# A fused attention and expert block: the order of the first copies and of one weight load

## The chip, the cores and the metric

The kernel runs on the 8 NeuronCores of one Trainium2 chip. Every core runs the same program on its own 2 of the 16 batch items; nothing is exchanged between cores. The metric is the device time in microseconds of the slowest core. A core has TensorE (PE) for matmuls, VectorE (DVE), ScalarE (ACT) and GpSimd (POOL) for elementwise work, and SyncE (SP), which here issues every DMA.

## The reference

For each batch item, 256 tokens attend to 1601 context rows with 16 query heads over 4 key-value heads, and then pass a block of 8 experts with the best 2 kept. Cut to what matters:

```python
xn = layernorm(x)                                  # 256 x 128 per item
Q = rope(xn @ Wq); K = rope(ctx @ Wk); V = ctx @ Wv  # 16, 4 and 4 heads of 64
scores = Q @ K.T * D ** -0.5 + rel_pos_bias[:, abs(i - j)]
scores = where(mask, scores, -1e9)
x = x + tanh(g_xattn) * (softmax(scores) @ V) @ Wo
x = x + tanh(g_ffn) * experts(layernorm(x))        # gelu MLPs, top 2 of 8
```

All of it is float32. The kernel reaches that accuracy with float16 matmuls by splitting a value into a high and a low half.

## The kernel before

A core has 2 batch items of 4 key-value heads, so 8 units (`UNITS`), one key-value head with its 4 query heads each. Two units make a pair (`PAIRS`, 4 of them), since two heads of 64 fill 128 partitions. The engines have programs of their own, written out by hand in order (`sp`, `pool`, `act`, `pe`, `dve`), and wait for each other on semaphores. An engine executes its program in order, so an instruction that waits holds all behind it.

**Preparation of a pair.** `prep_round` on PE multiplies context (rounds 0 to 6, keys) or normalised tokens (rounds 7 to 10, queries) by split weights; DVE multiplies by the rotary tables, POOL adds (`rope_sum`, L420). ACT then makes the high half in float16 (`key_high` L524, `query_high` L531) and POOL the low half (`key_low` L444, `query_low` L451). The weights of the queries come in two halves, `wq_f[:, 0]` for the pairs 0 and 2, and `wq_f[:, 1]` for the pairs 1 and 3. The first half is loaded at L340 and split at the beginning. The second is loaded at L355; ACT scales it in place (L627) and rounds it to the high half (L629, signals `wq_hi`), POOL subtracts for the low half (L470, signals `wq1_lo`). Its first reader is query round 7 of pair 1, on PE in step 5 of unit 0.

**Copies.** High and low halves are copied by DMA from SBUF to SBUF into the layouts that the score matmuls read. K1 and Q1 (the first copies, 64 rows of high halves, with a mask row and a row of maxima) serve the maxima and one of two score matmuls; K2 and Q2 (the second copies, high and low halves stacked) serve the other one. `keys_high` (L289 first, L291 second), `queries_high` (L304, L306), `keys_low` (L297) and `queries_low` (L312) issue them on SP; the high ones wait for `k_hi` and `q_hi`. A copy of keys has 200 KB, one of queries 128 KB, and each step issues two.

**Values.** `values` on PE multiplies the context by the value weights, 7 rounds for an item, alternating between the PSUM banks `mp` and `op`; `values_out` on ACT (L536) copies each round out and frees its bank. Four rounds (`V_AHEAD`) stand ahead of the first maxima, the other three between them, after every 8 chunks.

**Maxima.** For softmax, `chunk` (PE L734, DVE L1045 and L1048) computes each unit's scores once in 32 pieces, and DVE takes their maxima, with the bias window WB added where it applies. `turn_maxima`, `maxima_out` and the DMA `max_row` (L316) put the result as a row into Q1. Unit 0's 32 chunks run alone, ahead of everything else; the chunks of later units run beside the unit before them. `chunk(0, 0)` waits on PE for the K1 and Q1 copies and the mask rows, and on DVE for the bias window, which SP loads at L273.

**Units.** For each of 13 key tiles PE computes two score matmuls (L758 with K1 and Q1, L763 with K2 and Q2), DVE adds the bias near the diagonal (L1070), ACT takes the exponential (L554), PE multiplies by V (L781), POOL sums for the denominator (L437). The later stages (output projection, expert MLPs) are as they are in both kernels.

The order that the change touches is the one on SP behind the mask rows (L352 to L362) and the one on ACT behind `query_high(0)` (L625 to L632).

Of the kernel before, what the change touches and what calls it, by code (L numbers as in the profile page):

```python
# [58 lines left out]
VROUNDS = (KT + 1) // 2  # L59
# [41 lines left out]
def rows(t):  # L101

    return min(128, S2 - t * 128)
# [16 lines left out]
def flamingo_block(nc, x, ctxT, mask, g_x, g_f, wq, wk, wv, wo2, bias_f, bias_far, gateT, w1, b1T, w2, b2,  # L120
# [8 lines left out]
    with ctx:  # L129
# [6 lines left out]
        def sem(name):  # L136
            return ctx.enter_context(nc.semaphore(name))
# [81 lines left out]
        wq_f = stage[:, :, :].rearrange("p a c -> p (a c)")[:, 0:H // 2 * PW]\  # L219
# [10 lines left out]
        op, mp = bank["op"], bank["mp"]  # L230
# [16 lines left out]
        s = {n: sem(n) for n in names}  # L247
# [8 lines left out]
        def _(sp):  # L256
# [20 lines left out]
            def mask_rows(q):  # L277
                b, e = q // 2, 2 * (q % 2)
                if q >= 2:
                    sp.wait_ge(s["st_ps"], KT * (2 * q - 2))  # L280
                for g in (e, e + 1):
                    sp.dma_start(K1[MROW:MROW + 1, g, 0:S2], mask_dram[b:b + 1, :]).then_inc(s["row_in"], 16)

            def keys_high(q):

                e = 2 * (q % 2)
                sp.wait_ge(s["k_hi"], 2 * q + 2)
                for i in range(2):
                    sp.dma_start(K1[0:D, e + i, 0:S2], khp[i * D:(i + 1) * D, 0:S2]).then_inc(s["k1_in"], 16)  # L289
                for i in range(2):  # L290
                    sp.dma_start(K2[0:D, e + i, 0:S2], khp[i * D:(i + 1) * D, 0:S2]).then_inc(s["k2_in"], 16)  # L291

            def keys_low(q):
                e = 2 * (q % 2)
                sp.wait_ge(s["k_lo"], 2 * q + 2)
                for i in range(2):
                    sp.dma_start(K2[D:2 * D, e + i, 0:S2], klp[i * D:(i + 1) * D, 0:S2]).then_inc(s["k2_in"], 16)  # L297

            def queries_high(q):

                e = 2 * (q % 2)
                sp.wait_ge(s["q_hi"], q + 1)
                for i in range(2):
                    sp.dma_start(Q1[0:D, e + i, :], qhp[i * D:(i + 1) * D, :]).then_inc(s["q1_in"], 16)  # L304
                for i in range(2):
                    sp.dma_start(Q2[D:2 * D, e + i, :], qhp[i * D:(i + 1) * D, :]).then_inc(s["q2_in"], 16)  # L306

            def queries_low(q):
                e = 2 * (q % 2)
                sp.wait_ge(s["q_lo"], q + 1)  # L310
                for i in range(2):
                    sp.dma_start(Q2[0:D, e + i, :], qlp[i * D:(i + 1) * D, :]).then_inc(s["q2_in"], 16)  # L312
# [39 lines left out]
            sp.wait_ge(s["init_pool"], 2)  # L352
            mask_rows(0)
            mask_rows(1)
            sp.dma_start(wq_f[:, 1], wq[:, 1]).then_inc(s["wq1_in"], 16)  # L355
            keys_high(0)
            queries_high(0)
            keys_low(0)
            queries_low(0)
            for dst, src in ((wo_sb[:, :, :], wo2), (gate_sb[:, :], gateT), (b1_sb[:, :], b1T), (b2_sb[:, :], b2)):  # L360
                sp.dma_start(dst, src).then_inc(s["const_in"], 16)
            bias_window(1)  # L362
# [3 lines left out]
            for u in range(UNITS):  # L366
                q = u // 2 + 1
                if u == 0:
                    keys_high(q)
                    bias_window(u + 2)  # L370
                    max_row(u + 1)
                    queries_high(q)
                    keys_low(q)
                    queries_low(q)
                elif u % 2 == 0 and q < PAIRS:
                    mask_rows(q)
                    keys_high(q)
                    bias_window(u + 2)
                    keys_low(q)
                    queries_high(q)  # L380
                    max_row(u + 1)
                    queries_low(q)
                else:
                    if u + 2 < UNITS:
                        bias_window(u + 2)
                    if u + 1 < UNITS:
                        max_row(u + 1)
                for k in W_AFTER.get(u, ()):
                    weight_chunk(k)
# [108 lines left out]
        def _(act):  # L498
# [19 lines left out]
            def key_high(q, h):  # L518
                k0, n, done = KHALVES[h]
                act.wait_ge(s["rope_add"], ROUNDS * q + done)  # L520
                if h == 0 and q:
                    act.wait_ge(s["k1_in"], 32 * q)
                    act.wait_ge(s["k2_in"], 64 * q)
                act.activation(khp[:, k0:k0 + n], kr[:, k0:k0 + n], ACT.Copy).then_inc(s["k_hi"], 1)  # L524

            def query_high(q):
                act.wait_ge(s["rope_add"], ROUNDS * (q + 1))
                if q:
                    act.wait_ge(s["q1_in"], 32 * q)
                    act.wait_ge(s["q2_in"], 64 * q)  # L530
                act.activation(qhp[:, :], qr[:, :], ACT.Copy).then_inc(s["q_hi"], 1)  # L531

            def values_out(b, v, bk):
                act.wait_ge(s["v_ps"], VROUNDS * b + v + 1)
                n, r = (2, 128) if 2 * v + 1 < KT else (1, rows(2 * v))
                act.activation(V[0:r, b, 2 * v:2 * v + n, :],  # L536
                               bank[bk][0:r, 0:n * HKV * D].rearrange("p (t c) -> p t c", t=n), ACT.Copy,
                               scale=1.0 / SW).then_inc(s["v_sb"], 1)

            def exp(u, t):  # L540
                n, r = KT * u + t, rows(t)
                if t < NEAR:
                    act.wait_ge(s["bias_done"], (NEAR + 1) * u + t + 2)
                else:
                    act.wait_ge(s["st_ps"], n + 1)
                if n >= ERING:

                    act.wait_ge(s["pv_ps"], n - ERING + 1)
                    ou, ot = divmod(n - ERING, KT)
                    if ou == UNITS - 1 and ot in DVE_SUMS:  # L550
                        act.wait_ge(s["sum_dve"], max(DVE_SUMS.index(ot), 1))
                    else:
                        act.wait_ge(s["sum_up"], (KT - 1) * ou + pool_sums(ou, max(ot, 1)))
                act.activation(E[0:r, n % ERING, :], stp[n % 2][0:r, :], ACT.Exp).then_inc(s["e_up"], 1)  # L554
# [68 lines left out]
            weight_high(wv_hl[:, 0], wv_f, "wv_in", "wv_hi")  # L623
            key_high(0, 1)
            query_high(0)  # L625
            act.wait_ge(s["wq1_in"], 16)
            act.activation(wq_f[:, 1], wq_f[:, 1], ACT.Copy, scale=SW).then_inc(s["wq1_up"], 1)  # L627
            act.wait_ge(s["wq1_up"], 1)
            act.activation(wq_hl[:, 0, 1], wq_f[:, 1], ACT.Copy).then_inc(s["wq_hi"], 1)  # L629
            for v in range(VROUNDS):  # L630
                values_out(0, v, ("mp", "op")[v % 2])
            exp(0, 0)  # L632
            for u in range(UNITS):
                for t in range(KT):
# [8 lines left out]
                    if (u, t) in HIGHS:  # L643
                        q, h = HIGHS[u, t]
# [773 lines left out]
```

## Time and profile before

| | us |
|---|---|
| median of 3 runs | 439.16 (438.05 to 476.22) |
| the profiled execution | 437.9 |
| its span on the slowest core, core 1 | 436.1 |
| spans of the 8 cores | 428.5 to 436.1 |
| PE busy | 383.0 (88%) |
| DVE busy | 326.6 (75%) |
| POOL busy | 302.5 (69%) |
| ACT busy | 192.0 (44%) |

The span is the time from a core's first instruction to its last; the profiled execution's own time also holds what lies around it, 1.8 us. Busy shares are averages over stages: TensorE is busy for 88% of the span, and the chain of work that ended last goes through it for 63%. In the first 40 us TensorE has an idle stretch, which shows as a single digit in the profile's slices.

### The profile page before, as it was taken

The page shows a single profiled execution, that of the slowest core. Times are in us where ns is not written, and L with a number is a line of the kernel's source. Part 1 is how long each engine was busy: PE and PEld are TensorE (multiplying, and loading weights), DVE is VectorE, ACT ScalarE, POOL GpSimd, SP SyncE. Part 2 cuts the span into 40 slices and gives each one's busy share as a digit, 9 for nine tenths or more (in the row PEclk, how much of TensorE's full clock was granted, in tenths as well). Part 3 has the DMA queues.
Part 4 walks back from the last instruction along what each step waited for, and adds up shares of the span by engine and source line. Part 5 has one row for each costly group of instructions (what it writes and reads, how often), then busy time and mean ns, then how long its engine had stood idle before and what let it go on. Part 6 is the DMA issues. An engine that isn't in the chain of part 4 may idle for free.

```text
span 436.1 us, 6314 instructions; the slowest of 8 cores (428.5 to 436.1 us)
## 1 busy us (share of the span) xinstructions
PE 383.0 (88%) x2144; PEld 168.9 (39%) x2144; DVE 326.6 (75%) x783; ACT 192.0 (44%) x265; POOL 302.5 (69%) x166
## 2 busy tenths in 40 slices
PE   0845879999999999999999999996998889888795
PEld 0533233332334233433433332231223223577684
DVE  4852979878686877468876858778778667599996
ACT  4324105345532634452344246353434575676451
POOL 8392018987998797587869887993897582255564
PEclk9995879999999999999999999997999898999999
DMA  6999500424400360213025132403000211000000
GB/s 158 291 191 234 152 0 2 123 97 113 144 2 1 79 180 20 56 37 108 0 61 165 35 83 105 129 0 96 2 0 13 85 49 49 2 0 2 2 15 12
DMA packets 13687, 31.53 MB, mean 72 GB/s; under 512 B 2084, under 2 KB 3374, under 8 KB 13656
## 3 DMA queue, kind: packets, MB, share of 16 engines
q1 hardware_dynamic: 13656, 31.14, 26.8%
q8 instruction: 17, 0.28, 0.3%
q14 instruction: 14, 0.11, 0.1%
HBM read 22.72 MB, written 0.33 MB: 53 GB/s over the span
## 4 chain that ended last, share of the span: by engine, by line
PE 63%; DVE 20%; issue 3%; ACT 3%; DVEq 0%; POOL 0%; ACTq 0%
PE op L781 21%; PE st L758 10%; PE pa L734 10%; PE st L763 9%; DVE arena L1214 5%; PE mp L687 3%; DVE arena L1124 2%; DVE pm L1048 2%; PE mp L797 2%; DVE junk L1045 2%; DVE X L1233 2%; PE mp L688 2%; PE mp L689 2%; PE mp L808 1%; DVE st L1070 1%
## 5 line engine op out<-in xcount | busy, mean ns | idle before, releaser
L437 POOL TENSOR_TENSOR esum<-esum,E 128x1024 f32<-128x1024 f32 (+1 forms) x83 | 196.2, 2364 | 31.6 <-ACT E L554 24.4
L554 ACT ACTIVATE E<-st 128x1024 f32<-128x1024 f32 (+1 forms) x104 | 106.4, 1023 | 174.4 <-PE st L763 93.0
L781 PE MATMUL op<-E,V 128*64 128x512 f32 (+1 forms) x416 | 113.4, 629 | 0.0
L758 PE MATMUL st<-Q,K 66*128 66x512 f16 (+1 forms) x208 | 78.4, 388 | 8.4 <-ACT E L554 8.4
L1048 DVE TENSOR_REDUCE pm<-pa 128x1 f32<-128x481 f32 x112 | 70.4, 652 | 18.5 <-PE pa L734 18.2
L763 PE MATMUL st<-Q,K 128*128 128x512 f16 (+1 forms) x208 | 79.0, 386 | 0.0
L734 PE MATMUL pa<-K,Q 65*128 65x320 f16 x224 | 76.2, 341 | 0.6 <-issue 0.3
L1045 DVE CUSTOM_DVE_ANT_0 junk<-pa,WB 128x320 f32<-128x320 f32 x112 | 54.2, 490 | 19.5 <-PE pa L734 14.3
L1070 DVE SCALAR_TENSOR_TENSOR st<-WB,anyb,st 128x512 f32<-128x512 f32 (+1 forms) x48 | 47.9, 1016 | 12.1 <-PE st L758 9.6
L734 PEld LDWEIGHTS pa<-K,Q 65*128 65x128 f16 x224 | 21.8, 98 | 68.1 <-DVE pm L1045 37.3
L493 POOL TENSOR_TENSOR arena<-arena 128x320 f16<-128x320 f32 x32 | 29.9, 936 | 23.7 <-DVE arena L1214 22.2
L758 PEld LDWEIGHTS st<-Q,K 66*128 66x128 f16 (+1 forms) x208 | 20.8, 100 | 48.2 <-ACT E L554 25.3
L432 POOL TENSOR_TENSOR esum<-E 128x1024 f32<-128x1024 f32 x8 | 18.9, 2357 | 26.0 <-ACT E L554 26.0
L781 PEld LDWEIGHTS op<-E,V 128*64 128x64 f32 (+1 forms) x416 | 21.5, 137 | 32.7 <-issue 25.6
L607 ACT ACTIVATE arena<-st,b_sb 128x256 f32<-128x256 f32 x64 | 24.8, 478 | 17.7 <-POOL arena L493 17.6
L420 POOL TENSOR_TENSOR arena<-arena 128x256 f32<-128x256 f32 (+1 forms) x14 | 11.4, 836 | 29.9 <-DVE arena L1013 29.9
L875 PE MATMUL pa<-arena 128*128 128x128 f16 x128 | 22.4, 220 | 9.2 <-DVE X L1233 7.4
L763 PEld LDWEIGHTS st<-Q,K 128*128 128x128 f16 (+1 forms) x208 | 20.3, 100 | 25.1 <-issue 6.3
L1124 DVE SCALAR_TENSOR_TENSOR arena<-stage,arena 128x512 f16<-128x512 f32 x16 | 24.4, 1552 | 4.7 <-ACT arena L595 4.7
L687 PE MATMUL mp<-arena 128*128 128x256 f16 (+2 forms) x56 | 15.2, 277 | 11.6 <-ACT V L536 8.7
L1214 DVE CAST arena<-arena 128x512 f16<-128x512 f32 x32 | 23.2, 726 | 1.5 <-ACT arena L607 1.4
L877 PE MATMUL pa<-arena 128*128 128x128 f16 x128 | 22.4, 219 | 0.0
(163 smaller groups left out, 562.2 us busy)
## 6 DMA issues: line engine op xcount, KB each, us to landing
WB<-bias_rel SPq DMA_DIRECT2D x8, 1536.0 KB, 8.8
K<-arena SPq DMA_DIRECT2D x24, 200.1 KB, 4.7
stage<-in_w SPq DMA_DIRECT2D x8, 512.0 KB, 4.3
Q<-arena SPq DMA_DIRECT2D x24, 128.0 KB, 2.4
arena<-in_ctxT SPq DMA_DIRECT2D x2, 512.0 KB, 9.5
arena<-in_rope_k SPq DMA_DIRECT2D x2, 512.0 KB, 9.0
stage<-in_wq SPq DMA_DIRECT2D x2, 512.0 KB, 12.1
arena<-in_ctxT SPq DMA_DIRECT2D x2, 288.5 KB, 11.6
```

The costliest lines, as they stand in the source:

```text
L437: pool.tensor_tensor(acc[0:r], acc[0:r], E[0:r, n % ERING, :], ALU.add).then_inc(s["sum_up"], 1)
L493: pool.tensor_tensor(hid_l[n % 2][:, c], hid[n % 2][:, c], hid_h[n % 2][:, c], ALU.subtract)\
L554: act.activation(E[0:r, n % ERING, :], stp[n % 2][0:r, :], ACT.Exp).then_inc(s["e_up"], 1)
L734: pe.matmul(bank[bk][:, 0:n], Q1[0:MROW + 1, g, hq * 128:(hq + 1) * 128], K1[0:MROW + 1, g, k0:k0 + n], start=True, stop=True).then_inc(s[ ...
L758: last = pe.matmul(o, K1[0:XROW + 1, g, k], Q1[0:XROW + 1, g, cols], start=first, stop=not first)
L763: last = pe.matmul(o, K2[:, g, k], Q2[:, g, cols], start=first, stop=not first)
L781: last = pe.matmul(op[hf * D:hf * D + D, :], V[0:r, b, t, g * D:(g + 1) * D], E[0:r, n % ERING, hf * 512:hf * 512 + 512], start=(t == 0), ...
L1045: dve.tensor_tensor_reduce(junk[:, i % 2, 0:n], src, WB[v % 2][:, j, a:a + n], 1.0, -3.0e38, ALU.add, ALU.max, pm[:, hq, c:c + 1]).then_in ...
L1048: dve.tensor_reduce(pm[:, hq, c:c + 1], src, AX.X, ALU.max).then_inc(s["pa_max"], 1)
L1070: dve.scalar_tensor_tensor(p3, WB[u % 2][:, j0:j0 + nj, t * 128:t * 128 + w], anyb[:, b:b + 1], p3, ALU.mult, ALU.add).then_inc(s["bias_do ...
L1124: dve.scalar_tensor_tensor(W_l[:, c], stage[:, k % 2, c0:c0 + FC // 2], SW, W_h[:, c], ALU.mult, ALU.subtract)\
L1214: dve.tensor_copy(hid_h[n % 2][:, c], hid[n % 2][:, c]).then_inc(s["hid_hi"], 1)
```

## The change

Two steps move; no instruction is added, removed or altered. On SP, `keys_high` and `queries_high` of pair 0 are cut into a first and a second part, and both first parts (K1, Q1) are issued ahead of both second parts (K2, Q2); the load of the second half of the query weights goes from in front of them to behind all the copies of pair 0. On ACT, the split of that half goes from in front of the 7 `values_out` of item 0 to behind them. The later pairs keep their order: for them `keys_high` and `queries_high` call both parts in turn.

```diff
-            def keys_high(q):
+            def keys_first(q):
                 e = 2 * (q % 2)
                 sp.wait_ge(s["k_hi"], 2 * q + 2)
                 for i in range(2):
                     sp.dma_start(K1[0:D, e + i, 0:S2], khp[i * D:(i + 1) * D, 0:S2]).then_inc(s["k1_in"], 16)
+
+            def keys_second(q):
+                e = 2 * (q % 2)
                 for i in range(2):
                     sp.dma_start(K2[0:D, e + i, 0:S2], khp[i * D:(i + 1) * D, 0:S2]).then_inc(s["k2_in"], 16)
+
+            def keys_high(q):
+                keys_first(q)
+                keys_second(q)
...
             mask_rows(0)
             mask_rows(1)
-            sp.dma_start(wq_f[:, 1], wq[:, 1]).then_inc(s["wq1_in"], 16)
-            keys_high(0)
-            queries_high(0)
+            keys_first(0)
+            queries_first(0)
+            keys_second(0)
+            queries_second(0)
             keys_low(0)
             queries_low(0)
+            sp.dma_start(wq_f[:, 1], wq[:, 1]).then_inc(s["wq1_in"], 16)
...
             query_high(0)
+            for v in range(VROUNDS):
+                values_out(0, v, ("mp", "op")[v % 2])
             act.wait_ge(s["wq1_in"], 16)
             act.activation(wq_f[:, 1], wq_f[:, 1], ACT.Copy, scale=SW).then_inc(s["wq1_up"], 1)
             act.wait_ge(s["wq1_up"], 1)
             act.activation(wq_hl[:, 0, 1], wq_f[:, 1], ACT.Copy).then_inc(s["wq_hi"], 1)
-            for v in range(VROUNDS):
-                values_out(0, v, ("mp", "op")[v % 2])
             exp(0, 0)
```

`queries_high` is cut in the same way as `keys_high`, into `queries_first` (which waits for `q_hi`) and `queries_second`.

## Rows read from the trace of the kernel before

**Rows 1.** All cores: span from first to last instruction, granted TensorE clock.
```profile
core 0: 435.4 us, clock 0.945
core 1: 436.1 us, clock 0.961
...
core 7: 428.5 us, clock 0.960
```

**Rows 2.** Timeline, core 1, TensorE: start, us, line, operation, [idle before <-releaser].
```profile
28.76 0.27 PE L689 MATMUL op<-arena 128*128 128x256 f16 x1
37.77 0.39 PE L687 MATMUL mp<-arena 128*128 128x256 f16 x1 [8.73 <-ACT V L536]
...
40.30 1.81 PE L734 MATMUL st<-K,Q 65*128 65x320 f16 x5
```

**Rows 3.** Timeline, core 7, TensorE, the first chunk.
```profile
32.90 1.81 PE L734 MATMUL st<-K,Q 65*128 65x320 f16 x5
```

**Rows 4.** Timeline, core 0, TensorE, the first chunk.
```profile
37.19 1.76 PE L734 MATMUL st<-K,Q 65*128 65x320 f16 x5 [0.44 <-DMA Q<-arena]
```

**Rows 5.** Timeline, core 1, ScalarE, from the query copy to the first exponential.
```profile
28.08 1.06 ACT L531 ACTIVATE arena<-arena 128x1024 f16<-128x1024 f32 x1 [2.90 <-POOL arena L420]
35.08 1.06 ACT L627 ACTIVATE stage<-stage 128x1024 f32<-128x1024 f32 x1 [5.94 <-DMA stage<-in_wq]
...
37.13 0.58 ACT L536 ACTIVATE V<-mp 128x512 f32<-128x512 f32 x1
...
50.58 0.38 ACT L536 ACTIVATE V<-mp 65x256 f32<-65x256 f32 x1 [3.08 <-PE mp L689]
63.36 1.02 ACT L554 ACTIVATE E<-st 128x1024 f32<-128x1024 f32 x1 [12.41 <-DVE st L1070]
```

**Rows 6.** Timeline, core 1, SP's queue: when each DMA is issued.
```profile
19.88 0.36 SPq L355 DMA_DIRECT2D stage<-in_wq  x1
...
35.07 0.58 SPq L361 DMA_DIRECT2D wo_sb<-in_wo  x1
...
58.28 0.73 SPq L316 DMA_DIRECT2D Q<-mT  x1
```

**Rows 7.** Line 273, core 1, first bias window: first and last issue, issue to landing.
```profile
L273 SPq DMA_DIRECT2D WB<-bias_rel x1: 382/382/382, 17.7 to 17.7; - x1
...
DMA to landing us min/median/max: 13.6/13.6/13.6
```

**Rows 8.** Line 289, core 1, the two K1 copies of pair 0.
```profile
L289 SPq DMA_DIRECT2D K<-arena x2: 568/572/577, 25.2 to 25.8; - x2
...
DMA to landing us min/median/max: 5.4/8.2/10.9
```

**Rows 9.** Line 304, core 1, the two Q1 copies of pair 0.
```profile
L304 SPq DMA_DIRECT2D Q<-arena x2: 462/522/582, 29.2 to 29.7; - x2
...
DMA to landing us min/median/max: 5.7/7.9/10.1
```

**Rows 10.** Line 304, core 1, the two Q1 copies of pair 1, quiet queue.
```profile
L304 SPq DMA_DIRECT2D Q<-arena x2: 557/570/584, 97.8 to 98.4; - x2
...
DMA to landing us min/median/max: 2.4/2.4/2.4
```

**Rows 11.** Line 304, core 0, the two Q1 copies of pair 0.
```profile
L304 SPq DMA_DIRECT2D Q<-arena x2: 462/530/597, 29.6 to 30.1; - x2
...
DMA to landing us min/median/max: 5.9/6.4/6.9
```

**Rows 12.** Timeline, core 1, VectorE, the first chunk.
```profile
40.96 0.49 DVE L1045 CUSTOM_DVE_ANT_0 junk<-st,WB 128x320 f32<-128x320 f32 x1 [12.62 <-PE st L734]
```

**Rows 13.** Timeline, core 1, POOL, the first sum of pair 1.
```profile
60.04 0.73 POOL L420 TENSOR_TENSOR arena<-arena 128x256 f32<-128x256 f32 x1 [20.61 <-DVE arena L1013]
```

**Rows 14.** Windows, core 1: us; busy per engine; granted clock, DMA share, GB/s.
```profile
34.00:44.00 10.00, 6.23 (x27) 3.71 (x27) 2.66 (x9) 4.85 (x7) 2.13 (x1) 0.53 1.05 248
...
50.00:60.00 10.00, 8.08 (x27) 3.12 (x26) 8.36 (x25) 0.38 (x1) 0.00 (x0) 0.51 0.01 4
```

More of the change, by code:

```diff
@@ L297, in keys_low, with queries_first @@
                     sp.dma_start(K2[D:2 * D, e + i, 0:S2], klp[i * D:(i + 1) * D, 0:S2]).then_inc(s["k2_in"], 16)
-            def queries_high(q):
+            def queries_first(q):
                 e = 2 * (q % 2)
@@ L304, in queries_high, with queries_second @@
                     sp.dma_start(Q1[0:D, e + i, :], qhp[i * D:(i + 1) * D, :]).then_inc(s["q1_in"], 16)
+            def queries_second(q):
+                e = 2 * (q % 2)
                 for i in range(2):
                     sp.dma_start(Q2[D:2 * D, e + i, :], qhp[i * D:(i + 1) * D, :]).then_inc(s["q2_in"], 16)
+            def queries_high(q):
+                queries_first(q)
+                queries_second(q)
             def queries_low(q):
```

## The prediction

> **What bounds the kernel now.** Start with the cores, because the metric is the slowest one. Core 1 ends last at 436.1 us, core 0 at 435.4, core 7 first at 428.5 [rows 1]: 7.6 us apart on the same program. Then look where each core begins the first maxima: the first matmul of `chunk(0, 0)` starts at 40.30 us on core 1 [rows 2], 32.90 on core 7 [rows 3] and 37.19 on core 0 [rows 4]. From there to the end take 395.8, 395.6 and 398.2 us. So nearly all of the spread is made ahead of that matmul, and what moves it moves the end one for one; what the 2.4 us of core 0 are is the TensorE clock's history, a spread that I keep as a bound.
>
> What holds that matmul? In core 1's timeline of TensorE the two first rounds of values end at 28.76 + 0.27 = 29.03 us, then TensorE stands idle for 8.73 us until ScalarE has emptied a bank of values [rows 2]. ScalarE's timeline says why: it finishes the first queries' high half at 28.08 + 1.06 = 29.14, waits 5.94 us for the load of the second half of the query weights, which lands at 35.08, spends 2 x 1.06 us on it, and only at 37.13 copies out the first values [rows 5]. That load was issued at 19.88 [rows 6], so it was 15.2 us on its way: it stood behind the bias window, which was issued at 17.7 and landed at 17.7 + 13.6 = 31.3 [rows 7].
>
> The second gate is hidden behind the first on core 1 and open on core 0: the first copies (K1, Q1) that `chunk` waits for. K1's two copies, issued at 25.2 and 25.8, land up to 10.9 us after issue, at 36.7 at the latest [rows 8]. Q1's, issued at 29.2 and 29.7, land up to 10.1 us later, at 39.8 at the latest [rows 9], against 2.4 us for the same copies of the next pair, on a quiet queue [rows 10]. On core 0 Q1 lands at 30.1 + 6.9 = 37.0 [rows 11], and its chunk at 37.19 does wait for it, 0.44 us [rows 4]. VectorE is no gate: it has been idle for 12.62 us when the first chunk reaches it at 40.96 [rows 12].
>
> **The change, part by part.** (a) ScalarE: the wait and both halves of the split leave the path. At 29.14 it goes straight to `values_out(0, 0)`, 0.58 us [rows 5], so TensorE's third round can start at about 29.8. Two rounds are twelve matmuls and took 40.30 - 37.77 = 2.5 us here [rows 2], so TensorE is free at 32.3 at the latest instead of 40.3. This alone would be 8 us, and it isn't the sum, because K1 and Q1 are late next.
>
> (b) The order on SP. K1's issue stays where it is (it waits for `k_hi`), and so does Q1's: 29.2 and 29.7, since SP waits for `q_hi` at 29.14 both before and after. What changes is what lies ahead of Q1 in the queue: the 512 KB of the weight load and the 400 KB of K2's high copies. Their time on core 1, in its last arrivals: weight load 35.08 - 31.3 = 3.8 us [rows 5, 7]; from K1's last arrival to Q1's, 39.8 - 36.7 = 3.1 us pass for K2 and Q1 together, of which K2 has 400 of 656 KB, 1.9 us [rows 8, 9]. Without these 5.7 us Q1 lands at 34.1. Bounds: 29.7 + 2.4 = 32.1 if the queue is quiet [rows 9, 10], 39.8 if order makes no difference. I take 34.1, as both removed pieces have their own duration in rows. Core 0: 37.0 - 5.7 = 31.3 would lie under its own floor of 30.1 + 2.4 = 32.5 [rows 10, 11], so 32.5. With the 0.2 us from landing to matmul that core 0 shows (37.0 to 37.19), the first chunk starts at 34.3 on core 1 and 32.7 on core 0. TensorE's own readiness (32.3) and the bias window (31.3) lie under both.
>
> (c) What is moved past what. K2's high copies go out behind Q1's at about 30.3, not behind K1's at 26.4 [rows 8, 9]; Q2, K2's and Q2's low copies keep about their places. Their first readers are the first scores, which the first exponential reads at 63.36 [rows 5], 23 us after the first chunk: no cost. The weight load goes out at about 35.1, where the first constant goes now [rows 6], and constants, second bias window and second context each go one issue (0.36 us [rows 6]) later. Queue time is not lost except in the hole while SP waits for `q_hi`; all transfers end at about 50 us now (the share of the DMA engines is 0.01 from 50 to 60 [rows 14]), and the hole, at most the 2.4 us of Q1's quiet copies [rows 10], may make that 52. The row of maxima is issued at 58.28 now [rows 6], at about 52.3 then: it may meet the tail of the queue. Bounds 0 to 1.5 us; I take 0, as TensorE computes three rounds of the next pair meanwhile, eighteen matmuls or 3.8 us at the 0.21 us apiece of the twelve above.
>
> (d) The split, now behind the last values. They are copied out at 50.58 + 0.38 = 50.96 now, some 45 then, and the load, 35.1 plus the queue, is there by then: it takes Q2's last place, and nothing of the queue lives past 50. ScalarE's 2.1 us end near 47; its next work is the first exponential, at 63.36 now [rows 5], 57.4 then: 10 us of cover. POOL's subtraction follows by 49, and its next sum, at 60.04 now after 20.61 us of idleness [rows 13], is due at about 54: 5 us of cover. The half weights themselves are read in the sixth step of the first unit, later still. So nothing is charged; without the cover it would be up to 2.1 us on ScalarE and as much on POOL.
>
> **Sum.** Core 1: 34.3 + 395.8 = 430.1 us, 6.0 less. Core 0: 32.7 + 398.2 = 430.9, 4.5 less. The slowest core goes from 436.1 to 430.9, 5.2 us. The profiled execution took 437.9 us, so 432.7 on its scale. That execution is 1.3 us under the median of the runs (439.16) and 0.15 under the lowest (438.05); I add 0.7, half-way between. Forecast: 432.7 + 0.7 = 433.4 us.
>
> A weighing on TensorE's clock. Core 1's granted clock is 0.53 in 34 to 44 us, nearly all of it the lower of the two levels, after the idle stretch; and 0.51 in 50 to 60 [rows 14]. The gap left ahead of the first chunk is some 2 us, for 8.73, so the stage may run at the upper level: the twelve matmuls would gain half of 2.5 us, which Q1's landing hides, and the eighteen half of 3.8, of which I give 1 us to the path, an estimate, as VectorE has work of its own there: 432.4 us. I don't take it, since the clock is low again in 50 to 60 after TensorE had been at work for 10 us. The Trainium skill (TensorE: Matmul & The Clock Gate, section HAM oscillation — how this bites in real kernels) says that a gap in TensorE's work sends the clock down and the next burst starts cold. By that rule the gap that remains may still do so, and 433.4 stands; without it 432.4. Core 0's tail, 398.2 against 395.6, is what the clock can cost on the other side.
>
> **The rivals.** *The order makes no difference.* Q1's copies move SBUF to SBUF, and one lagging engine of the 16 may set its landing whatever stands ahead: K1's own two copies, 0.6 us apart in issue, land 5.4 and 10.9 us after it [rows 8]. Then core 0 stays at 37.0, and the time at 437 to 438.6. Against it: the same copies take 2.4 us on a quiet queue [rows 10].
>
> *Half of it is given back.* The hole in the queue shifts the tail, the row of maxima lands behind the second context, and a core's tail goes from 395.8 to 398.2 by the clock: 430.1 + 2.4 = 432.5 us on core 1, or 430.9 + 1.5 = 432.4 on core 0: 435 in all.
>
> *The clock helps.* The shorter gap keeps the upper level through the first maxima and the rounds behind them: 1 us less, 432.4, and if core 0's tail falls to 395.6 as well, core 1 sets the end at 430.1 - 1, which is 431.6. For it speaks core 7, which starts at 32.90 and has the shortest tail; against it its tail is only 0.2 us shorter than core 1's.
>
> *The weight load becomes the wait: slower.* It now stands last, and ScalarE waits for it ahead of the first exponential, with POOL's subtraction and its next sums behind that. It costs something when it lands later than 57.4 - 2.1 = 55.3 us, and the kernel ends later than before when it lands after 63.36 - 2.1 = 61.2; over 2% slower needs 70. The time is the landing plus 2.1 us, plus what follows 63.36 now. Against it, all of the queue is empty at 50 today and the load isn't last: constants, bias window and context stand behind it. The Trainium skill (DMA: Bandwidth & Descriptors, section Rules for kernel authors) advises to issue a DMA early and to wait for its semaphore late; the change issues this one 15 us later than it could be. By that rule it would be the loser; the trace has 10 us between its probable landing and the point where it costs.
>
> **How the numbers follow.** Forecast 60%, no difference 10%, half given back 14%, the clock helps 12%, slower by the load 4%. The likeliest gives 433.4 us; its own bounds are 432.6 (both cores with a tail of 395.8) and 435 (core 1 with one of 398.2). The range reaches down to the helped clock with a quiet queue, 32.7 + 395.6 - 1 = 427.3 on the slowest core, which gives 429.8, and up to the unchanged order, 438.6. About 2% (8.8 us, under 430.4) is what a measurement of this kernel can tell from no change: faster by more than that needs the helped clock and the quiet queue together, 7%; slower by more than that 4%; within it 89%.
>
> **What would show it.** On ScalarE, `values_out` starts right behind the query copy at about 29 us with no wait on the weight load; TensorE's 8.73 us are gone; Q1's landing falls from 10.1 us after issue to 3 to 5; the first chunk waits for Q1, at 32.5 to 34.5; VectorE's wait for it is about 6 us, not 12.62; the load's split stands between the last values and the first exponential without a wait. I am wrong if Q1 lands past 36, if the first chunk waits for something else (K1, the bias window), if TensorE waits ahead of the first scores for the row of maxima, or if the tail behind the first chunk leaves 395.6 to 398.2.

## The result, and the profile after

| | before | changed |
|---|---|---|
| median | 438.61 us (437.98 to 476.22, 4 runs) | 433.13 us (432.09 to 433.8, 4 runs) |
| ratio | 1 | 0.9878, 95% interval 0.9848 to 0.9907 |
| slowest span of the profiled execution | 436.1 us, core 1 | 432.0 us, core 2 |

The change makes the kernel 1.2% faster, 5.3 us by the ratio. The 95% interval lies below 1, and the gain is within the 2% that the prediction held likely. The forecast was 433.4 us. The medians here and below count every run, while the ratios leave out those in which one die was disturbed as a whole, 476.22 in the first column among them.

All cores: span, granted TensorE clock; beside [rows 1].

```profile
core 0: 427.4 us, clock 0.960
core 1: 429.1 us, clock 0.968
core 2: 432.0 us, clock 0.953
core 3: 426.5 us, clock 0.968
...
core 7: 429.8 us, clock 0.956
```

Every core that was late is earlier, and the last one is another core. (Core 7, the earliest before, is 1.3 us later.) The last core's timeline of TensorE, beside [rows 2, 4] (start, us, line, operation, [idle before <-releaser]):

```profile
31.09 0.28 PE L705 MATMUL mp<-arena 128*128 128x256 f16 x1 [0.65 <-ACT V L554]
...
33.68 0.84 PE L752 MATMUL st<-K,Q 65*128 65x320 f16 x4 [1.11 <-DMA Q<-arena]
```

The wait for ScalarE is 0.65 us where it was 8.73, and the first chunk now waits for Q1 by name. ScalarE of the same core, beside [rows 5]:

```profile
29.49 1.06 ACT L549 ACTIVATE arena<-arena 128x1024 f16<-128x1024 f32 x1 [2.91 <-POOL arena L438]
30.45 0.58 ACT L554 ACTIVATE V<-mp 128x512 f32<-128x512 f32 x1
...
43.65 0.38 ACT L554 ACTIVATE V<-mp 65x256 f32<-65x256 f32 x1 [3.43 <-PE mp L707]
44.74 1.06 ACT L647 ACTIVATE stage<-stage 128x1024 f32<-128x1024 f32 x1 [0.71 <-DMA stage<-in_wq]
...
56.63 1.02 ACT L572 ACTIVATE E<-st 128x1024 f32<-128x1024 f32 x1 [9.75 <-DVE st L1088]
```

The values follow the query copy at once. The split of the late load stands between the last values and the first exponential, waits 0.71 us for its load, and has 9.75 us of idleness behind it. Last, Q1's copies, core 2, beside [rows 9, 10]:

```profile
L312 SPq DMA_DIRECT2D Q<-arena x2: 462/530/598, 30.6 to 31.1; - x2
...
DMA to landing us min/median/max: 2.2/2.3/2.4
```

They take 2.2 to 2.4 us, as on a quiet queue [rows 10], although K2's copies are issued right behind them. The Trainium skill (DMA: Bandwidth & Descriptors, section Queues, rings and completion order) says that each DMA engine takes a queue's descriptors in ring order. The trace agrees on this core: what is issued behind Q1 does not delay it.

### The profile page after: what moved, and what is told of

The parts are those of the page before. It is cut to its first block, busy times and chain, and to the rows that moved or that the text cites. A ratio compares the mean times of both kernels' runs of the same rounds, so it can differ in the third digit from the quotient of the medians.

```text
span 432.0 us, 6314 instructions; the slowest of 8 cores (426.5 to 432.0 us)
## 1 busy us (share of the span) xinstructions
PE 384.3 (89%) x2144; PEld 167.4 (39%) x2144; DVE 326.0 (75%) x783; ACT 192.1 (44%) x265; POOL 301.0 (70%) x166
## 4 chain that ended last, share of the span: by engine, by line
PE 65%; DVE 22%; issue 4%; DMA 3%; ACT 3%; SPq 1%; POOL 1%; DVEq 0%; ACTq 0%
PE op L799 22%; PE st L776 11%; PE pa L752 10%; PE st L781 10%; DVE arena L1232 5%; PE mp L705 3%; DVE arena L1142 2%; DVE pm L1066 2%; DMA ident<-in_ident 2%; DVE junk L1063 2%; PE mp L815 2%; DVE X L1251 2%; PE mp L706 2%; PE mp L707 2%; DVE st L1088 2%
## 5 line engine op out<-in xcount | busy, mean ns | idle before, releaser
L776 PE MATMUL st<-Q,K 66*128 66x512 f16 (+1 forms) x208 | 79.8, 394 | 8.2 <-ACT E L572 8.2
L781 PE MATMUL st<-Q,K 128*128 128x512 f16 (+1 forms) x208 | 80.5, 393 | 0.0
L511 POOL TENSOR_TENSOR arena<-arena 128x320 f16<-128x320 f32 x32 | 30.0, 936 | 23.7 <-DVE arena L1232 22.2
L893 PE MATMUL pa<-arena 128*128 128x128 f16 x128 | 22.4, 220 | 9.2 <-DVE X L1251 7.4
L895 PE MATMUL pa<-arena 128*128 128x128 f16 x128 | 22.4, 219 | 0.0
L894 PE MATMUL pa<-arena 128*128 128x128 f16 x128 | 22.4, 219 | 0.0
L438 POOL TENSOR_TENSOR arena<-arena 128x256 f32<-128x256 f32 (+1 forms) x14 | 9.9, 725 | 16.4 <-DVE arena L1031 16.4
```

Source lines behind the costliest of these rows:

```text
L511: pool.tensor_tensor(hid_l[n % 2][:, c], hid[n % 2][:, c], hid_h[n % 2][:, c], ALU.subtract)\
L776: last = pe.matmul(o, K1[0:XROW + 1, g, k], Q1[0:XROW + 1, g, cols], start=first, stop=not first)
L781: last = pe.matmul(o, K2[:, g, k], Q2[:, g, cols], start=first, stop=not first)
```

## The experiments

Ratios are to the kernel before, run on the same chip. The diffs are shortened to the steps that move.

| kernel | median, us | ratio | 95% interval |
|---|---|---|---|
| changed | 433.13 | 0.9878 | 0.9848 to 0.9907 |
| ScalarE's step alone | 437.9 | 1.0018 | 0.9994 to 1.0042 |
| SP's step alone | 448.6 | 1.0245 | 1.0207 to 1.0284 |
| changed, weight load early | 436.42 | 0.9959 | 0.9936 to 0.9981 |
| changed, copies in the old order | 433.99 | 0.992 | 0.989 to 0.9949 |
| changed, row of maxima ahead of the context | 433.48 | 0.9899 | 0.9864 to 0.9934 |
| changed, weight load last | 433.3 | 0.9904 | 0.9871 to 0.9937 |
| changed, identity early | 432.51 | 0.988 | 0.9845 to 0.9916 |
| the row, the identity and semaphores | 432.89 | 0.9891 | 0.9863 to 0.9919 |
| the same, first query weights later on VectorE | 433.94 | 0.9904 | 0.9875 to 0.9932 |
| changed, again | 434.36 | 0.9886 | 0.985 to 0.9922 |

### ScalarE's step alone

```diff
 (kernel before, ScalarE)
             query_high(0)
+            values_out(0, v, ...) for the 7 rounds
             wait for wq1_in; split
-            values_out(0, v, ...) for the 7 rounds
```

> The kernel before, with only the step on ScalarE moved: the split of the second half of the query weights behind the seven value copies; SP's order as before. Theory (two gates in series: ScalarE's wait, and behind it Q1's landing, which the queue's order sets): the 8.7 us gap of TensorE goes, but Q1 still lands at 36 to 40 us, so the first chunk starts at 36 to 40 us and waits for the Q1 copy by name; time 437 to 438.6, no more than 1 us under the kernel before. Rival (ScalarE's wait is the only gate and the order of the copies is idle): first chunk at 31 to 33 us, 431 to 433.

No gain at all: 1.0018. TensorE's timeline on the slowest core, 5, shows where the 8.73 us went:

```profile
37.42 1.76 PE L734 MATMUL st<-K,Q 65*128 65x320 f16 x5 [6.49 <-DMA Q<-arena]
```

The wait has changed its name. TensorE does its value rounds early and then waits 6.49 us for Q1, whose copies land at 29.4 + 7.7 = 37.1, as late as ever:

```profile
L304 SPq DMA_DIRECT2D Q<-arena x2: 462/522/582, 28.9 to 29.4; - x2
...
DMA to landing us min/median/max: 6.4/7.0/7.7
```

The rival, that ScalarE's wait is the only gate, falls. The kernel before shows it too when all its cores are read: on five of the eight (0, 2, 4, 5 and 6) the first chunk already waited for Q1 by name, 0.44 to 1.56 us, behind ScalarE's wait. The longest of them, on core 6:

```profile
36.94 1.76 PE L734 MATMUL st<-K,Q 65*128 65x320 f16 x5 [1.56 <-DMA Q<-arena]
```

### SP's step alone

```diff
 (changed kernel, ScalarE)
             query_high(0)
-            values_out(0, v, ...) for the 7 rounds
             wait for wq1_in; split
+            values_out(0, v, ...) for the 7 rounds
```

> The changed kernel with ScalarE's order as before: first copies ahead and the weight load behind all copies on SP, but the split stays in front of the value copies. Theory: ScalarE waits for the load where it now lands, 38 to 44 us, then 2.1 us of split, 0.6 us of value copy and 2.5 us for two rounds of values, so the first chunk starts 5.2 us behind the landing, at 44 to 49 us: 6 to 9 us slower than the kernel before, 444 to 448. Rival (the order of the copies is the whole gain and ScalarE's order is idle): 433.

Slower by 2.45%, 11 us by the medians, a little more than the expected 6 to 9 us. On core 6, ScalarE first, then TensorE:

```profile
44.60 1.06 ACT L645 ACTIVATE stage<-stage 128x1024 f32<-128x1024 f32 x1 [13.31 <-DMA stage<-in_wq]
...
46.65 0.58 ACT L554 ACTIVATE V<-mp 128x512 f32<-128x512 f32 x1
```

```profile
47.28 0.39 PE L705 MATMUL mp<-arena 128*128 128x256 f16 x1 [16.10 <-ACT V L554]
49.81 1.14 PE L752 MATMUL st<-K,Q 65*128 65x320 f16 x3
```

The load lands at 44.60 and the first chunk starts 5.2 us later, at 49.81, as worked out; the landing, and with it the chunk and the time, lie just past their expected ranges (38 to 44, 44 to 49 and 444 to 448). One half of the change is worth nothing and the other half costs 11 us; together they gain 5.3. The first chunk waits for the later of two gates, and each step removes one of them (SP's step also makes ScalarE's gate later).

### The two pieces of the queue, one at a time

```diff
 (changed kernel with the weight load early)
             mask_rows(1)
+            sp.dma_start(wq_f[:, 1], wq[:, 1])
             keys_first(0); queries_first(0); keys_second(0); queries_second(0)
             keys_low(0); queries_low(0)
-            sp.dma_start(wq_f[:, 1], wq[:, 1])
```

> The changed kernel with the weight load back at its early place, ahead of all copies; first copies still ahead of second ones, split still behind the values. Theory with the sizes of the prediction: only K2's share, 1.9 us, is taken from Q1's landing: first chunk at 35 to 38 us, 436 to 437. Rival (the weight load does not delay the copies, only K2 does): first chunk at 33 to 34, 433.

```diff
 (changed kernel with the copies in the old order)
-            keys_first(0); queries_first(0); keys_second(0); queries_second(0)
+            keys_high(0); queries_high(0)
             keys_low(0); queries_low(0)
             sp.dma_start(wq_f[:, 1], wq[:, 1])
```

> The changed kernel with the old order of the copies (K1, K2, Q1, Q2) but the weight load still behind them. Theory: K2's 400 KB stand ahead of Q1 again, 1.9 us: first chunk at 34.5 to 36 us, 434.5 to 435.5. Rival (the load is all of it, since Q1 is issued so late that K2 is through by then): first chunk at 33.5, same as the changed kernel, 433.

The wait of TensorE's first chunk for Q1 on the slowest core, in its timeline, with the weight load early (core 3) and with the copies in the old order (core 7):

```profile
36.29 1.76 PE L752 MATMUL st<-K,Q 65*128 65x320 f16 x5 [4.28 <-DMA Q<-arena]
```

```profile
34.36 0.84 PE L750 MATMUL st<-K,Q 65*128 65x320 f16 x4 [2.10 <-DMA Q<-arena]
```

And Q1's two copies on the same cores (line 312), in the same order:

```profile
DMA to landing us min/median/max: 4.6/5.5/6.5
```

```profile
DMA to landing us min/median/max: 3.3/3.3/3.3
```

So Q1's longest flight, from issue to landing, on the slowest core is 7.7 us with both pieces ahead of it (ScalarE's step alone), 6.5 without K2, 3.3 without the load, 2.4 without either. In time, from the ratios with ScalarE's step in all of them and 437.6 us for the kernel before: taking K2 away gains 0.0059 or 2.6 us, the load 0.0098 or 4.3 us, both 0.0140 or 6.1 us. The prediction had 1.9, 3.8 and 5.7. Each difference is uncertain by 1 to 2 us, so the times agree with these sizes and do not settle them. Both together give less than the sum of the two, as they would with a floor of 2.4 us, but by no more than the uncertainty. The load early keeps to its expectation (436.42 us, chunk at 36.29); the old order lies a little under its own (433.99 us, chunk at 34.36).

One core of one execution can mislead, as the cores differ. The median over the eight cores of Q1's longest flight is 6.4 us with both pieces ahead (3.8 to 7.7), 4.5 with the load ahead (3.0 to 6.7), 3.4 with K2 ahead (3.1 to 4.8) and 2.4 with neither (2.3 to 4.7). So both pieces delay Q1, and the load is the larger one in the middle, although the ranges overlap.

### The row of maxima

```diff
 (changed kernel, SP)
+            max_row(0)
             context(1, 0); context(1, 1)
-            max_row(0)
```

> The changed kernel with the two loads of the second item's context issued behind unit 0's row of maxima instead of ahead of it. In the changed kernel's trace TensorE waits 0.68 and 0.62 us for that row on cores 5 and 6, whose queues are still full, and not on the others. Theory (the row meets the tail of the queue, as the third rival had it, at a price of at most 0.7 us): the row lands under 3 us after its issue on every core, no core waits for it ahead of its first high scores, and the time is 432.5 to 433.2. Rival (the row waits for something else than the queue): the waits stay, 433.

In the changed kernel TensorE waits for that row on cores 5 and 6, in this order:

```profile
53.58 0.82 PE L776 MATMUL st<-Q,K 66*128 66x512 f16 x3 [0.68 <-DMA Q<-mT]
...
53.91 0.82 PE L776 MATMUL st<-Q,K 66*128 66x512 f16 x3 [0.62 <-DMA Q<-mT]
```

With the row ahead, core 5 shows the same matmuls with no wait:

```profile
53.17 0.81 PE L776 MATMUL st<-Q,K 66*128 66x512 f16 x3
```

No core waits. So the wait was the queue's tail. (In the prediction the second rival names this row, not the third.) The expected time, 432.5 to 433.2, is not told from the changed kernel's (0.9899 against 0.9878, intervals overlapping): cores 5 and 6, 427.6 and 428.3 us in the changed kernel, were some 4 us from being the slowest.

### The load last in the queue

```diff
 (changed kernel, SP)
             queries_low(0)
-            sp.dma_start(wq_f[:, 1], wq[:, 1])
             constants; bias_window(1); context(1, 0); context(1, 1)
+            sp.dma_start(wq_f[:, 1], wq[:, 1])
             max_row(0)
```

> The changed kernel with the load of the second half of the query weights issued still later, last in the queue, behind the second bias window and the second context. Theory (the load costs nothing until it lands past 55 us): it lands at 48 to 54 us, ScalarE waits for it 5 to 10 us behind the last values, the split ends before the first exponential or within 1 us of it, and the time stays at 432.5 to 434. Rival (a late load costs what it is late, as the advice to issue early would have it): 9 to 10 us later than in the changed kernel, 440 to 443.

Nothing is lost that can be told from the changed kernel: 0.9904 beside 0.9878, intervals overlapping, where the rival had 9 to 10 us. ScalarE waits 7.8 to 11.0 us for the load on the eight cores. Core 4 shows the cover used up to its end, in ScalarE's timeline:

```profile
51.45 1.06 ACT L647 ACTIVATE stage<-stage 128x1024 f32<-128x1024 f32 x1 [10.16 <-DMA stage<-in_wq]
52.55 1.06 ACT L649 ACTIVATE arena<-stage 128x1024 f16<-128x1024 f32 x1
53.51 1.01 ACT L572 ACTIVATE E<-st 128x1024 f32<-128x1024 f32 x1
```

The first exponential follows the split without a gap. It is not late yet: it starts 22.6 us after the first chunk, and 22.7 in the changed kernel on the same core. By the order of ScalarE's program a load that lands later than 51.45 would hold it back on that core; no run goes there. The point where lateness begins to count is thus the first exponential minus 2.1 us, as the fourth rival had it, and the changed kernel's load at 44.74 is well ahead of it.

### What is late next: three small edits

```diff
 (identity early, SP)
+            sp.dma_start(ident[:, :], ident_in)
             rope_keys(0, 2)
-            sp.dma_start(ident[:, :], ident_in)
```

> The changed kernel with the 64 KB load of the identity issued ahead of the first 512 KB of the key table instead of behind them. In the changed kernel's chain of waits this load ends at 14.88 us on core 2, 9.93 us after its issue, and VectorE stands for it. Theory (Q1's landing is now set by when the query copy ends, so whatever makes the preparation earlier moves the end): VectorE's mask row is ready about 1 us earlier, the query copy ends 0.7 to 1.3 us earlier, and the time falls by as much, to 431.8 to 432.4. Rival (the queue, not the query copy, sets Q1's landing): the query copy ends earlier and Q1 lands when it did, 433.

```diff
 (the row, the identity and semaphores of the first head's copies)
+            context behind max_row(0), identity ahead of rope_keys(0, 2), and
-                    pe.wait_ge(s["k1_in"], 32); pe.wait_ge(s["q1_in"], 32)
+                    pe.wait_ge(s["k1_a"], 16); pe.wait_ge(s["q1_a"], 16)
```

> The changed kernel with the row of maxima ahead of the second context, the identity ahead of the key table, and semaphores of their own for the first head's K1 and Q1 copies of pair 0, so that the first chunk waits for one copy of each and not for both. Theory: 0.3 us by the row, 1 us by the identity, and 0.5 us (the second copy's issue) by the semaphores: 430.8 to 431.8. Rival (the queue sets Q1's landing): no more than 0.5 us under the changed kernel.

```diff
 (the same, VectorE)
-                if r == 2: weight_low(wq_hl[:, 1, 0], ...)
                 if r == 4: turned_low(0, TT * 128, 1)
+                if r == 5: weight_low(wq_hl[:, 1, 0], ...)
```

> The kernel with all three small edits (row of maxima, identity, first head's semaphores), and in it VectorE's low half of the first query weights moved from behind key round 2 to behind key round 5. In the trace with the early identity, VectorE waits there up to 2.97 us for ScalarE, which waits for that load, and the key rounds that don't need it stand behind (TensorE idles 3.42 us for VectorE on core 6). Theory (the same pattern as in the change: an engine stopped for a load that the work behind it does not need, on the chain to the query copy): the wait in front of key round 3 is gone, the query copy starts 0.4 to 2 us earlier on the cores that waited, and the time is 430.5 to 432. Rival (the query rounds need these weights and wait instead, so the query copy ends when it did): no gain, 432.5 to 433.

> The changed kernel unaltered, beside the previous one on the same chip, so that edits worth 0.5 to 2 us can be told from the chip's own spread. Theory: 432.5 to 433.5, about 1.2% under the kernel before, and 0.5 to 2 us over the kernel with all four edits. Rival (all small edits are idle): the two agree within 0.5 us.

None of the three can be told from the changed kernel: 0.988, 0.9891 and 0.9904 beside 0.9878 and 0.9886 of its two measurements. The expectations of 1 us and more fall; the last kernel was to be 0.5 to 2 us faster than the changed one beside it, and is not. The traces show how: the wait on a load passes to the next load. With the identity early, VectorE on core 6 stands for the first query weights, which ScalarE waits for; with that step moved, it stands for a later piece of the key table. One line of each:

```profile
19.95 1.23 DVE L1009 SCALAR_TENSOR_TENSOR arena<-stage,arena 128x1024 f16<-128x1024 f32 x1 [2.97 <-ACT arena L519]
```

```profile
20.26 0.69 DVE L1039 TENSOR_TENSOR arena<-pa,arena 128x512 f32<-128x512 f32 x1 [2.97 <-DMA arena<-in_rope_k]
```

That both are 2.97 us is chance: with the identity early the first wait is 0.95 to 3.26 us on seven cores, and with the step moved the second is 0.9 to 2.97 on seven. The semaphores did what they were to do (the first chunk's wait for Q1 is 0.50 us on the slowest core where it was 1.11), but the query copy itself is as late as the loads make it. That the loads of the first 20 us bound this stage is how these traces read; no run takes a load out, so it stays open by how much.

## Why the prediction was right, and where it was not

**Right.** (a) ScalarE's wait left the path, and the gain was what Q1 left of it, not the 8 us; the run of ScalarE's step alone shows that without (b) nothing is left. (b) Order decides: the first rival, that the order makes no difference, falls with that run, which differs from the changed kernel in SP's order alone (1.0018 and 0.9878), and with the runs of the two pieces. (d) The late load costs nothing that shows, and the last rival falls with the load placed still later. The Trainium skill (DMA: Bandwidth & Descriptors, section Rules for kernel authors) advises to issue a DMA early and wait for it late. The runs bear out the second half: with the late wait a landing as late as 51.45 us was free on core 4, and with the early wait one at 44.60 cost 11 us. The first half does not hold for this load: issued early it stands ahead of Q1, and the ratio is 0.9959 where it is 0.9878 with the late issue.

**The sum came out by luck in part.** The slowest span was to fall by 5.2 us, to 430.9, on core 0. In the profiled executions it fell by 4.1, to 432.0, on core 2. The 0.7 us from the profiled execution to the median was too much as well: it was taken from a median of three runs, 439.16, that counts 476.22 in, and in the changed kernel the profiled execution is 0.7 us above the median (433.8 and 433.13). So a span 1.1 us too low and a last term 1.4 us too high left 0.3 us of error.

**Mis-sized in (b): Q1's landing on the slow core.** It was worked out as 39.8 - 5.7 = 34.1, by the last arrivals on core 1, 4.4 us after its second issue. Measured on the core that ends last: 2.4 us at most after issue, which is the lower bound that I had listed for it and not taken. Only core 6 (2.7 to 3.1 us) and core 7 (3.4 to 4.7 us, where the first chunk waits 2.64) are above 2.5. The lag that core 1 had in [rows 8, 9] was of that execution, not of the queue's bytes alone: with the same bytes ahead, the longest flight in the kernel before is 3.3 to 7.7 us on the other seven cores.

Against this error stood another: (b) took Q1's issue as fixed at 29.7, and it is at 31.1 on core 2, 1.4 us later, because the query copy ends at 30.55. So the first chunk starts at 33.68 on core 2 where 34.3 stood for core 1. It now follows the end of the query copy, plus issue and flight, on most cores, and the remaining spread is that of the copy. That one moves by itself: on core 0 it ends at 29.53 in the kernel before, at 27.67 in the changed one and at 29.40 in the changed one's second measurement.

**Wrong in the sum: the tail as a core's own.** I gave core 0 the tail of 398.2 us that it had [rows 1, 4] and made it the slowest. It is not a property of the core:

```profile
30.77 0.84 PE L752 MATMUL st<-K,Q 65*128 65x320 f16 x4 [1.08 <-DMA Q<-arena]
```

From there core 0 has 427.4 - 30.8 = 396.6 us, and core 2 has 432.0 - 33.7 = 398.3. The clock goes with it; that it makes the difference is how the rows read, no run sets it. Windows of core 2 and of core 1, behind it, in the changed kernel (us; busy time of TensorE, its weight loads, VectorE, ScalarE and GpSimd; granted clock, DMA share, GB/s):

```profile
290.00:305.00 15.00, 11.92 (x31) 2.94 (x32) 10.50 (x20) 4.58 (x5) 7.05 (x3) 0.66 0.23 70
...
325.00:345.00 20.00, 16.81 (x65) 5.36 (x65) 14.32 (x19) 9.23 (x15) 11.76 (x6) 0.83 0.17 53
```

```profile
290.00:305.00 15.00, 12.03 (x40) 3.36 (x40) 11.50 (x23) 6.03 (x7) 7.05 (x3) 0.77 0.21 70
...
325.00:345.00 20.00, 16.74 (x67) 4.63 (x67) 13.39 (x19) 10.36 (x17) 12.74 (x6) 0.91 0.18 53
```

Around the same gaps in TensorE's work core 2 is granted 0.66 and 0.83 where core 1 has 0.77 and 0.91, so it is longer at the lower of the clock's two levels (1.2 and 2.4 GHz) in both. The spread of 395.6 to 398.2 was a good measure for the slowest of eight, but adding its top to core 0 came out near by luck: core 0 ends at 427.4, not at 430.9, and another core has the long tail. In the executions here tails run from 395 to 399 us.

**The small misses.** (c) took 0 for the row of maxima; it is 0.6 to 0.7 us on two cores that don't set the end, inside the stated 0 to 1.5, though a wait for that row was named as a sign of being wrong. So was a tail outside 395.6 to 398.2; they run from 395.2 to 398.3 here. (d) had the load landed before it is wanted; ScalarE waits 0.71 us for it on cores 2 and 6, off the path. VectorE was to wait about 6 us for its first chunk; it is 4.42 on core 2, where VectorE's own work ahead of it ends later, at 29.74 us.

**The helped clock came in part.** It shows first in the two rounds of values ahead of the first chunk, core 1 before and core 2 in the changed kernel:

```profile
37.77:40.30 2.53, 2.53 (x12) 1.74 (x13) 0.00 (x0) 1.02 (x2) 1.66 (x1) 0.50 1.07 203
```

```profile
31.09:32.57 1.48, 1.48 (x12) 1.09 (x12) 0.00 (x0) 1.03 (x2) 1.48 (x2) 1.00 0.54 126
```

The twelve matmuls behind the 8.73 us gap ran at the lower level, 0.50, those behind the 0.65 us gap at the upper one, 1.00. The Trainium skill (TensorE: Matmul & The Clock Gate, section HAM oscillation — how this bites in real kernels) says that a wait of TensorE can send the clock down, so that the next burst starts cold; these rows agree. The 1.05 us are hidden behind Q1's landing, as the prediction said.

From the first chunk to the first exponential, cores 0 and 1 before, then cores 0 and 2 in the changed kernel:

```profile
37.19:61.55 24.36, 22.29 (x76) 9.64 (x76) 19.99 (x57) 1.77 (x4) 2.18 (x3) 0.54 0.52 138
...
40.30:63.36 23.06, 19.44 (x77) 8.49 (x75) 19.81 (x57) 2.17 (x4) 2.16 (x3) 0.71 0.39 116
```

```profile
30.77:54.38 23.61, 20.68 (x76) 8.72 (x76) 19.90 (x57) 3.58 (x5) 5.56 (x5) 0.64 0.73 197
...
33.68:56.63 22.95, 19.49 (x76) 8.27 (x76) 19.72 (x57) 3.69 (x5) 5.54 (x5) 0.70 0.80 203
```

Core 1 before had the clock of core 2 in the changed kernel, 0.71 and 0.70, and a stage as long, 23.06 and 22.95 us, so between the cores that end last nothing was to be gained. (The 0.53 of [rows 14] is mostly the gap and the rounds of values, not this stage.) On core 0 the stage was 1.3 us longer than on core 1, at 0.54, which is about half of its longer tail; in the changed kernel it is 0.75 us shorter, at 0.64. Over the eight cores the median of the stage went from 23.7 to 23.0 us. So the clock gave most cores some of the 1 us that the third rival had, and the slowest core none.

## What to carry to other kernels

When an engine waits in its program for a load, ask of each instruction behind it whether it needs the load, and then ask what would be late next: here moving the wait alone gained nothing, because a copy queued behind the same load was the second gate, and reordering the queue alone cost 11 us, because the wait for the load stayed where it was. Price the next gate from its own landing and from a row of the same transfer on a quiet queue; the floor was the better estimate. When a time is the slowest of eight cores, carry the spread of the tails to the sum, not one core's tail.

## What the runs showed that was not expected

A single 512 KB load in front of two 128 KB copies between SBUF regions held them longer than 400 KB of such copies did, by the median of the eight cores (Q1's longest flight 4.5 us with the load ahead, 3.4 with K2 ahead, 2.4 with neither); on single cores the order of the first two can turn. And the small edits, each of which removed a wait that the trace showed, moved nothing measurable: where VectorE no longer stood for one load of the first 20 us, it stood for the next.
